# An attention block with look-ahead: four stacked q/k buffers, score products for the maximum four heads earlier, and other PSUM banks

### What does this kernel compute?

```python
# x: (32, 256, 128); 16 heads of 8; slopes: one ALiBi slope for each head
q, k, v = (split_heads(x @ w.T) for w in (wq, wk, wv))        # (32, 16, 256, 8)
attn = einsum('bhqd,bhkd->bhqk', q, k) / sqrt(8)
attn = attn + slopes[None, :, None, None] * -abs(pos_k - pos_q)
attn = softmax(attn, axis=-1)                                  # over 256 keys
x1 = layernorm(x + merge_heads(einsum('bhqk,bhkd->bhqd', attn, v)) @ wo.T + bo)
h = silu(tlin(x1, w1)) * tlin(x1, w2)                          # 128 -> 512, tlin(x, w) = (x @ w.T) * s
h = gelu(tlin(gelu(tlin(h, h1)), h2))                          # 512 -> 512 -> 512
out = layernorm(x1 + tlin(h, w3))                              # 512 -> 128
```

### What was edited?

- The scores for the maximum run four heads further ahead: slot k holds head k+4 of entry t+1 and, in the last four slots, heads 0 to 3 of entry t+2. The stacked q/k operands have four buffers instead of two and are loaded in one piece for each group of heads; the loop is unrolled four times.
- The three banks `ps_a` also take the turned maxima (`max 0`, `max 1`), in a rotation of 18 uses. The exponential's scores have three banks `ps_b` instead of two. The bank pair `ps_m` becomes a single bank.
- The negated maximum goes into two bf16 pieces instead of three; DVE writes the second one itself and the two POOL operations for it are gone. Its DMAs fall from 6 to 4 for each half.
- The small products stood behind slots 1, 5, 9 and 13 (their removed lines are left out below), and now stand at four places (behind slots 2, 6, 10, 14), each next to a quarter of the probability-value product, and follow one another through the single bank.
- The splits of the feed-forward weights (11 pieces) go from ACT and DVE to POOL. There is one more filling step at the start.

```diff
+MPARTS = 2
...
-KB = KA + PARTS
+KB = KA + MPARTS
...
-PV_AT = (5, 9, 13)
-LAST_PV = 1
+WINDOWS = (2, 6, 10, 14)
+AHEAD = 4
+STACKS = 4
+B_BANK = (0, 1, 2, 0, 1, 2, 0, 2, 1, 0, 2, 1, 0, 2, 1, 2)
+A_USES = [*range(7), "max 0", *range(7, 15), "max 1", 15]
+A_BANKS = 3
...
-A_BANK = [1 if h == 3 else (h - 4) % HEADS % 3 for h in range(HEADS)]
-
-
-def a_released(b, h):
-
-    before = [g for g in range(h - HEADS, h) if A_BANK[g % HEADS] == A_BANK[h]][-1]
-    return b * HEADS + before + 1
+def b_released(t, k):
+
+    before = [g for g in range(k - HEADS, k) if B_BANK[g % HEADS] == B_BANK[k]][-1]
+    return t * HEADS + before + 1
+
+
+def a_slot(t, k):
+
+    n = k + AHEAD
+    return t + 1 + n // HEADS, n % HEADS
+
+
+def a_bank(use):
+
+    return A_USES.index(use) % A_BANKS
+
+
+def a_before(t, use):
+
+    at = A_USES.index(use) - A_BANKS
+    return t + at // len(A_USES), A_USES[at % len(A_USES)]
...
-        qk_sb = sb("qk_sb", [P, PARTS, 2, SEQ], BF16)
+        qk_sb = [sb(f"qk_sb{i}", [P, PARTS, 2, SEQ], BF16) for i in range(2)]
         qk_rest = sb("qk_rest", [P, 2, SEQ])
-        qk_stack = [sb(f"qk_stack{i}", [P, 2, HG, SEQ], BF16) for i in range(2)]
+        qk_stack = [sb(f"qk_stack{i}", [P, 2, HG, SEQ], BF16) for i in range(STACKS)]
...
-        mrow = [[sb(f"mrow{i}_{r}", [BLK * HALF, P], BF16) for r in range(PARTS)] for i in range(2)]
-        mrest = [sb(f"mrest{i}", [BLK * HALF, P]) for i in range(2)]
+        mrow = [sb(f"mrow{i}", [BLK * HALF, MPARTS, P], BF16) for i in range(2)]
...
-        ps_b = [ctx.enter_context(nc.psum_tensor(f"ps_b{i}", [P, 512], F32)) for i in range(2)]
+        ps_a = [ctx.enter_context(nc.psum_tensor(f"ps_a{i}", [P, 512], F32)) for i in range(A_BANKS)]
+        ps_b = [ctx.enter_context(nc.psum_tensor(f"ps_b{i}", [P, 512], F32)) for i in range(3)]
         ps_o = ctx.enter_context(nc.psum_tensor("ps_o", [P, 2, SEQ], F32))
-        ps_m = [ctx.enter_context(nc.psum_tensor(f"ps_m{i}", [P, 512], F32)) for i in range(2)]
+        ps_m = ctx.enter_context(nc.psum_tensor("ps_m", [P, 512], F32))
...
-        STEPS = dict(first=-3, loop_from=3, loop_to=BATCH - 5, last=BATCH + 1, unroll=2)
+        STEPS = dict(first=-4, loop_from=4, loop_to=BATCH - 8, last=BATCH + 1, unroll=4)
...
+            def max_rows(b, i, hf):
+
+                wait_apart(sp, m_left, b * 2 + hf + 1, passed["sp"])
+                for r in range(MPARTS):
                     for g in range(GROUPS):
                         row = g * TILE + MROW + r
-                        dst = q_stack[par][row:row + 1, hf * HH:(hf + 1) * HH, :]
+                        dst = qk_stack[i][row:row + 1, 0, hf * HH:(hf + 1) * HH, :]
                         sp.dma_start(dst.rearrange("p h (b q) -> p (h b) q", b=BLK),
-                                     mrow[hf][r][g * HH * BLK:(g + 1) * HH * BLK, :]).then_inc(m_landed[hf], DMA)
+                                     mrow[hf][g * HH * BLK:(g + 1) * HH * BLK, r, :]).then_inc(m_landed[hf], DMA)
...
+                if live(t + 1, BATCH):
+                    max_rows(t + 1, (s + 1) % STACKS, 0)
+                if live(t + 3, BATCH):
+                    wait_apart(sp, spilled, (t + 4) * len(SPILLS) * DMA, passed["sp"])
+                    if live(t - 1, BATCH):
+                        wait_apart(sp, scores_b, t * HEADS, passed["sp"])
+                    if isinstance(t, int) and t + 3 < STACKS:
+                        sp.wait_ge(rows_laid[t + 3], 2)
+                    stack((s + 3) % STACKS, 1 - par)
...
+            def wait_a(t, use):
+
+                before, last = a_before(t, use)
+                if isinstance(last, str):
+                    if live(before + 1, BATCH):
+                        wait(pe, m_left, (before + 1) * 2 + int(last[-1]) + 1)
+                else:
+                    b, h = a_slot(before, last)
+                    if live(b, BATCH):
+                        wait(pe, max_done, b * HEADS + h + 1)
+
+            def score_max(i, h, k, qb):
 
                 g, j = h % GROUPS, h // GROUPS
                 rows_of = slice(g * TILE, g * TILE + KA)
-                pe.matmul(ps_a[A_BANK[h]][:, qb * SEQ:(qb + 1) * SEQ], q_stack[par][rows_of, j, qb * P:(qb + 1) * P],
-                          k_stack[par][rows_of, j, :], start=(qb == 0), stop=False, skip_group_check=True)
-
-            def score_exp(b, par, k, kb):
+                pe.matmul(ps_a[a_bank(k)][:, qb * SEQ:(qb + 1) * SEQ], q_stack[i][rows_of, j, qb * P:(qb + 1) * P],
+                          k_stack[i][rows_of, j, :], start=(qb == 0), stop=False, skip_group_check=True)
+
+            def score_exp(i, k, kb):
 
                 h = k ^ 1
                 g, j = h % GROUPS, h // GROUPS
                 rows_of = slice(g * TILE, g * TILE + KB)
-                pe.matmul(ps_b[k % 2][:, kb * SEQ:(kb + 1) * SEQ], k_stack[par][rows_of, j, kb * P:(kb + 1) * P],
-                          q_stack[par][rows_of, j, :], start=(kb == 0), stop=False, skip_group_check=True)
+                pe.matmul(ps_b[B_BANK[k]][:, kb * SEQ:(kb + 1) * SEQ], k_stack[i][rows_of, j, kb * P:(kb + 1) * P],
+                          q_stack[i][rows_of, j, :], start=(kb == 0), stop=False, skip_group_check=True)
...
-                in_a, in_b = live(t + 1, BATCH), live(t, BATCH)
+                b_a, h_a = a_slot(t, k)
+                i_a = (s + (1 if k < HEADS - AHEAD else 2)) % STACKS
+                in_a, in_b = live(b_a, BATCH), live(t, BATCH)
                 if in_a:
-                    if k % HALF == 0:
-                        wait(pe, stacked[k // HALF], (t + 2) * GROUPS * DMA)
-                    wait(pe, max_done, a_released(t + 1, k))
+                    if h_a == 0:
+                        wait(pe, stacked, (b_a + 1) * GROUPS * DMA)
+                    wait_a(t, k)
                 if in_b:
                     if k % HALF == 0:
-                        wait(pe, m_landed[k // HALF], (t + 1) * PARTS * GROUPS * DMA)
-                    wait(pe, exp_done, t * HEADS + k - 1)
+                        wait(pe, m_landed[k // HALF], (t + 1) * MPARTS * GROUPS * DMA)
+                    wait(pe, exp_done, b_released(t, k))
                 for half in range(BLK):
                     if in_a:
-                        score_max(t + 1, 1 - s, k, half)
+                        score_max(i_a, h_a, k, half)
                     if in_b:
-                        score_exp(t, s, k, half)
+                        score_exp(s, k, half)
                 for sub in range(2):
                     if in_a:
-                        mm_a = add_corner(ps_a[A_BANK[k]], k % GROUPS, 0, sub)
+                        mm_a = add_corner(ps_a[a_bank(k)], h_a % GROUPS, 0, sub)
                     if in_b:
-                        mm_b = add_corner(ps_b[k % 2], (k ^ 1) % GROUPS, 1, sub)
+                        mm_b = add_corner(ps_b[B_BANK[k]], (k ^ 1) % GROUPS, 1, sub)
...
+            def turn_max(t, hf):
+                use = f"max {hf}"
+                wait_a(t, use)
+                wait(pe, max_done, (t + 1) * HEADS + (hf + 1) * HALF)
+                pe.transpose(ps_a[a_bank(use)][0:BLK * HALF, 0:P], negmax[:, hf, :, :, :].rearrange("p g h a -> p (g h a)"),
                              id_sb[:]).then_inc(mT_done, 1)
 
-            def project(par, n, w):
-                return pe.matmul(ps_m[0][:, n * SEQ:(n + 1) * SEQ], w[:], xT_sb[par][:], start=True, stop=True,
-                                 skip_group_check=True)
+            def project_v(t, par):
+                if live(t + 3, BATCH):
+                    wait(pe, qk_left, t + 4)
+                elif live(t - 2, BATCH):
+                    wait(pe, oT_copied, t - 1)
+                wait(pe, xv_landed, (t + 1) * DMA)
+                for tb in range(BLK):
+                    mm = pe.matmul(ps_m[:, SEQ + tb * D:SEQ + (tb + 1) * D], xv_sb[par][:, tb * P:(tb + 1) * P],
+                                   wv_sb[:], start=True, stop=True, skip_group_check=True)
+                mm.then_inc(v_done, 1)
+
+            def project_out(t):
+                if live(t + 3, BATCH):
+                    wait(pe, qk_left, t + 4)
+                wait(pe, oT_copied, t - 1)
+                for qb in range(BLK):
+                    mm = pe.matmul(ps_m[:, qb * D:(qb + 1) * D], oT_sb[:, qb * P:(qb + 1) * P], wo_sb[:],
+                                   start=True, stop=True, skip_group_check=True)
+                mm.then_inc(wo_done, 1)
+
+            def turn_o(t):
+                if live(t, BATCH):
+                    wait(pe, v_copied, t + 1)
+                wait(pe, res_done, t - 1)
+                wait(pe, o_copied, t)
+                for qb in range(BLK):
+                    for j in range(2):
+                        mm = pe.transpose(ps_m[:, (qb * 2 + j) * P:(qb * 2 + j + 1) * P],
+                                          o_sb[:, j, qb * P:(qb + 1) * P], id_sb[:])
+                mm.then_inc(o_turned, 1)
+
+            def turn_norm(t):
```

(202 more changed lines are left out.)

165 lines of the change are left out of this document (46 added, 119 removed).

### What did one profiled run look like?

The page is one execution under the profiler, slowest core; times in us unless marked ns, Lnnn a source line. Parts: engine busy times, 40 slices in busy tenths (PEclk is TensorE's granted clock), DMA queues, the critical chain, the costliest instruction groups (busy, mean ns, idle before and its releaser), DMA issues. The chain is left out here.

```text
span 1018.4 us, 26080 instructions
## 1 busy us (share of the span) xinstructions
PE 842.7 (83%) x8322; PEld 588.0 (58%) x8322; DVE 682.4 (67%) x1405; ACT 614.8 (60%) x1102; POOL 237.6 (23%) x405
## 2 busy tenths in 40 slices
PE   1787787887887877878878877689999999999995
PEld 0454454555554544545545544468888888888884
DVE  3577676766766766766766766266677776777664
ACT  3165555555555564655555556367787777777773
POOL 2213332433333333333333323200000001000010
PEclk9998999999999998998998999799999999999998
DMA  4444443443443343434434442010111111111101
GB/s 144 117 123 111 111 120 101 115 121 103 110 133 104 108 124 112 109 113 114 115 104 115 116 126 62 22 37 22 32 41 42 36 37 31 31 46 37 31 22 42
DMA packets 116234, 84.95 MB, mean 83 GB/s; under 512 B 15904, under 2 KB 103072, under 8 KB 116192
## 3 DMA queue, kind: packets, MB, share of 16 engines
q1 hardware_dynamic: 115312, 81.52, 28.6%
q0 software_dynamic: 880, 2.88, 0.9%
HBM read 50.01 MB, written 33.55 MB: 82 GB/s over the span
## 5 line engine op out<-in xcount | busy, mean ns | idle before, releaser
L636 DVE TENSOR_REDUCE negmax<-ps_a 128x2 f32<-128x512 f32 x512 | 333.6, 685 | 158.9 <-PE ps_a L412 157.6
L558 ACT ACTIVATE probs<-ps_b 128x512 f32<-128x512 f32 x512 | 282.3, 597 | 257.7 <-PE ps_b L412 255.6
L397 PE MATMUL ps_a<-qk_stack 52*128 52x256 bf16 x1024 | 198.7, 284 | 131.5 <-DMA qk_stack<-mrow 67.8
L405 PE MATMUL ps_b<-qk_stack 55*128 55x256 bf16 x1024 | 196.5, 282 | 5.4 <-DMA qk_stack<-mrow 3.2
L397 PEld LDWEIGHTS ps_a<-qk_stack 52*128 52x128 bf16 x1024 | 67.1, 96 | 224.1 <-issue 113.2
L453 PE MATMUL ps_o<-probs,v_aug 128*32 128x256 f32 x2048 | 151.0, 417 | 0.0
L412 PE MATMUL ps_a<-corner_sb,eye_sb 64*128 64x128 bf16 x1024 | 144.8, 225 | 0.0
L412 PE MATMUL ps_b<-corner_sb,eye_sb 64*128 64x128 bf16 x1024 | 143.5, 222 | 0.0
L888 ACT ACTIVATE gelu_f<-ps_r,sc 128x512 f32<-128x512 f32 x128 | 88.2, 689 | 79.4 <-PE ps_r L829 71.8
L412 PEld LDWEIGHTS ps_a<-corner_sb,eye_sb 64*128 64x128 bf16 x1024 | 100.3, 99 | 8.3
L826 PE MATMUL ps_r<-g1h,h_hi 128*128 128x512 f32 x256 | 101.9, 398 | 2.3 <-DVE g1l L953 2.3
(11 more groups left out here) (101 smaller groups left out, 1430.3 us busy)
## 6 DMA issues: line engine op xcount, KB each, us to landing
qk_stack<-qk_scratch SPq DMA_DIRECT2D x128, 192.0 KB, 3.4
qk_scratch<-qk_sb SPq DMA_DIRECT2D x64, 192.0 KB, 2.2
qk_scratch<-qk_sb SPq DMA_DIRECT2D x64, 128.0 KB, 2.1
qk_stack<-mrow SPq DMA_DIRECT2D x384, 2.0 KB
xT_sb<-in_xT SPq DMA_DIRECT2D x32, 128.0 KB, 2.7
xv_sb<-in_xT SPq DMA_DIRECT2D x32, 128.0 KB, 3.3
x_sb<-in_x SPq DMA_DIRECT2D x32, 128.0 KB, 2.2
qk_scratch<-qk_sb SPq DMA_DIRECT2D x64, 64.0 KB, 1.8
```

The lines of the kernel that those rows point to most:

```text
L397: pe.matmul(ps_a[A_BANK[h]][:, qb * SEQ:(qb + 1) * SEQ], q_stack[par][rows_of, j, qb * P:(qb + 1) * P], k_stack[par][rows_of, j, :], start ...
L405: pe.matmul(ps_b[k % 2][:, kb * SEQ:(kb + 1) * SEQ], k_stack[par][rows_of, j, kb * P:(kb + 1) * P], q_stack[par][rows_of, j, :], start=(kb ...
L558: nc.scalar.activation(probs[:, h % HALF, :], ps_b[k % 2][:], ACT.Exp, scale=slope[h]).then_inc(exp_done, 1)
L636: nc.vector.tensor_reduce(negmax[:, k // HALF, k % GROUPS, k % HALF // GROUPS, :], ps_a[A_BANK[k]][:].rearrange("p (b k) -> p b k", b=BLK) ...
```

### How long did it take before?

| | |
|---|---|
| time, median of 3 runs | 1023.34 us (1020.26 to 1025.95) |
| the profiled execution's own time | 1020.23 us |
| its span | 1018.4 us, granted PE clock 0.962 in the mean |
| PE busy | 842.7 us (83%) |
| DVE busy | 682.4 us (67%) |
| ACT busy | 614.8 us (60%) |
| POOL busy | 237.6 us (23%) |
| hardware DMA queue | 28.6% of 16 engines' span |

### Did it help?

Faster: a run takes 3.7% less time than it did.

The changed kernel takes 986.37 us (median of 4 runs, 983.25 to 988.25) against 1024.07 us before in the same comparison: a ratio of 0.963, 95% interval 0.960 to 0.967. It is faster by 37.7 us; 78 us (1023 to 945) had been forecast, and the time lies just outside the range of 915 to 985 us.

A forecast was written before the change was run, and what follows sets the result against it. PE was taken to bound the attention step, which falls 2.7 us to 16.0 us: 1023 - 86 over 32 steps + 6 for the additional filling step = 943 us, said as 945, between 915 and 985 us.

The forecast's parts named there:

- third exponential bank: PE's waits for exponentials in the attention step: lets PE run one head further ahead of ACT, saving half of 3.0 us a step.
- PE bounds the step: Attention step: PE busy 14.8 us a step, DVE 13.2, ACT 10.8; PE loses time only in waits.
- waits for the maxima rows: PE and its weight loads in the attention step: 3.4 us a step, to go entirely with about ten slots of slack.
- the sum: Whole kernel: step of 16.0 us, 86 us saved over 32 steps, 6 us added for filling: 943 us, said as 945.
- 3.0 us for exponentials: PE and its weight loads waiting for exponentials to free a bank: 48.1 us in 300 us, 3.0 us a step.
- The single small-product bank: Slower case: hand-over in PE's path at four places, 4 us a step, about 1070 us; any slower outcome had chance 0.05.
- a floor: Attention step: with the waits cut to 13.8 us, PE's own work of 14.8 us a step becomes the limit.
- hand-overs: Attention step: 1.2 us added for DVE close behind and for PE, ACT and DVE following one another at four places.
- a milder danger: Granted clock: at 0.79, PE's 14.8 us would be 18.2 and the time about 1015 us; no separate chance given.
- additional filling step: Start of the kernel: one more filling step costs some 6 us, estimated from a first exponential at 45.6 us.

### Why was the prediction too low: the new order gave what was forecast, and a longer loop body took more than half of it back?

945 us had been forecast and 986.4 us was measured. The main cause of the measured outcome is a sum of two. The new order of the attention is worth 80.6 us: with the loop written out in both kernels, the time goes from 1017.8 us with the old order to 937.2 us with the new one. The changed kernel, however, runs that order in a loop of four steps where the kernel before had two, and this loop costs 49.1 us (986.4 us as it stands, 937.2 us written out), while the old one cost 5.6 us. So -80.6 + 49.1 - 5.6 = -37.1 us, the gain as measured (37.7 us in the comparison of the two kernels by themselves). The 80.6 us belong to the whole of the new order; of its parts only the third exponential bank was taken out alone.

- **That PE bounds the step and that its waits for the maxima rows (the rows of negated maxima that the exponential's scores need) would go: right.** They took 2.3 us a step of PE's own time in the trace of the kernel before and are in none of the rows of the changed one.
- **The step that failed is the sum: it had no term for the loop.** It counted 16.0 us for each of 32 steps, while the loop's unrolling from two to four was in the diff, unpriced. At each of the four jumps back PE stands still for 3.3 to 6.5 us and, after the scores of some more heads, for 1.2 to 3.3 us more (6.39 and 1.39 us at 253 us), released by nothing that the trace shows; around the jump looked at the granted clock falls from 1.00 to 0.59, 256-column matmuls take 0.42 instead of 0.27 us, and the step behind is longer, too. Together that is 10.1 us at this jump and 37 us over the four. That it is the body's length was shown by the kernel before with a body of four steps and no other change: 1064.0 us instead of 1023.4, with pauses of the same kind. With eight steps in the body and one jump the changed kernel took 955.4 us, so the loss goes with the number of jumps.
- **With four steps in the body the code is fetched anew in each round, with two it is not.** Between 140 and 555 us the instruction queue carried no packet in the kernel before, 48 in the changed one (9 of 16 KiB in each of three stretches of one round) and 50 in the old one with four steps in the body. Written out, the two kernels drew 38 and 45 packets in that time and had no such pause: code that is read straight on comes ahead of its use. That the jump waits for this fetch is inferred from the packets and the pauses going together. A packet takes 0.9 to 2.2 us, and why a pause lasts up to 6.6 us stays open.
- **How much code is kept.** Written out, the old order drew 38 packets of 16 KiB for the 22 steps in that time, 1.7 a step. So its body of two steps is some 56 KiB and one of four some 112 KiB, an estimate; the first was kept from jump to jump, the second was not. The Trainium skill, page "Runtime: NRT & Kernel Launch", section "Instruction fetch mechanics", has prefetch as sequential, and says that "A taken branch whose target isn't in the current 2-page window forces a DMA fetch of the target page before execution can continue". The fetching and the pauses of 6.39 and 6.64 us after a jump over four and eight steps agree with that. The window of two pages of 16 KiB does not, as the 56 KiB were kept; the measurement decides. The same section gives PE's instruction memory 128 KiB, above both estimates, and the runs do not show whether that is the bound. No run here looks for the exact length at which the fetching starts.
- **Another 12 us are the looped form itself.** In the changed kernel a looped step without a jump takes 17.0 us and one outside the loop 16.4 us, over 20 looped steps. The looped kernel runs more instructions (24978 in the profile against 22793 written out); whether they cost the 0.6 us was not tried. In the kernel before, the looped form has 26080 against 23241, and with its 11 jumps it cost 5.6 us in all.
- **The waits were read too large.** The forecast took 3.4 us a step for the maxima rows and 3.0 us for exponentials, sums over matmuls and weight loads that count most pauses twice. PE's own are 2.3 and 1.4 us, and with its 14.9 us of work they fill the step of 18.7 us; 6.4 us of waits would not fit in. The forecast came through this unharmed, since it set the step by PE's work.
- **The waits for the rows would not have paid in full by themselves.** With the old order and PE not waiting for the rows the kernel took 993.0 us, 30 us less and not the 74 us that these waits take on PE: PE then waited for exponentials, for the maximum on DVE and for the operands to be read back. The new order gained 80.6 us with four operand buffers, a third exponential bank and its other parts; which of them beside that bank took these waits away was not tried.
- **The third exponential bank was over-sized.** The forecast gave it half of 3.0 us a step; going back to two banks in the written-out kernel cost 14.6 us, under 0.5 us a step. PE then waited 8.2 us for exponentials in 300 us, and none with three banks.
- **The single small-product bank, the forecast's way to a slower kernel, did not take 4 us a step.** Written out, PE waits in 300 us 22.8 us for the second piece of the maxima row, which holds one of the maximum's banks since the change, and 16.2 us for the maximum itself where PE turns it; of the small-product bank no row of PE's waits remains.
- **The step came out right by luck.** 16.0 us had been put together from PE's work of 14.8 us as a floor and 1.2 us for hand-overs. Written out the step is 16.4 us, but PE is busy for 13.9 us of it (254.40 us in 300) and idle for 2.5 us. The floor was too high by 0.9 us: the granted clock was 1.00 there, and 0.95 in the same stretch of the kernel before, which would make up 0.7 us of it, an estimate (14.9 x 0.05). The allowance was too low by 1.3 us.
- **The clock was named as a milder danger, as low throughout.** It fell only behind the pauses at the jumps; written out, without them, the granted clock was 1.00 from 50 to 560 us.
- **The additional filling step** had been priced at 6 us; the first exponential starts at 46.9 instead of 45.6 us, 1.3 us later.

### What carries over to other kernels?

When a change lengthens a loop's body on PE, as a deeper rotation of buffers does, give the jump back a price of its own: look for "issue" pauses at a distance of one round, and for a rising count of instruction packets. Here the same schedule was 49 us faster written out, and this was more than any part of the order that was tried alone. A wait that ends last is worth only the distance to the next wait behind it: taking 74 us of PE's waits away by themselves gave 30 us. And check a sum of waits against the engine's idle time: rows of matmuls and of their weight loads can tell of the same pause.

### What did the runs show of the hardware?

A jump back on PE over a body of four steps made a first pause of 3.3 to 6.5 us (6.6 us over one of eight steps), and cost 8 to 10 us with the second pause and the slow clock behind it; over a body of two steps, 11 jumps and the looped form cost 5.6 us altogether. With the two-step body no instruction packet came in 415 us of the loop; with the four-step body 9 of 16 KiB came in each round. Written-out code of the same work streamed in with 64 instruction packets and without a pause of PE over 1.2 us in 510 us.
